# Two attentions in one kernel: products in two blocks, another order on VectorE, adjacency on ScalarE

**Profiler page.** One profiled execution on the slowest core, in us unless ns is written; L12 is line 12 of the kernel. 1 busy time (PEld: TensorE's weight loads), 2 busy tenths in 40 slices (PEclk: granted clock), 3 DMA queues, 4 the chain that ended last, 5 costly groups with the idle time before them and its releaser, 6 DMA issues.

```text
span 3126.7 us, 75383 instructions
## 1 busy us (share of the span) xinstructions
PE 3013.9 (96%) x27909; PEld 2052.0 (66%) x27909; DVE 2484.9 (79%) x6763; ACT 2006.7 (64%) x3709; POOL 1672.0 (53%) x1512
## 2 busy tenths in 40 slices
PE   6999999999999989999999999999999999999994
PEld 4666666666666646666666667777777777777773
DVE  6888888888888865666666668888888888888882
ACT  4666666666566665666666647777777777777773
POOL 2555555555555544444444445666666666666664
PEclk9999999999999999999999999999999999999997
DMA  5454444444444432322232234444444444444440
GB/s 176 128 143 147 140 137 135 142 130 141 133 140 133 144 94 78 72 78 78 75 75 78 72 117 135 137 137 144 142 139 142 143 141 141 137 137 137 141 126 30
DMA packets 360385, 382.56 MB, mean 122 GB/s; under 512 B 101312, under 2 KB 268864, under 8 KB 360000
## 3 DMA queue, kind: packets, MB, share of 16 engines
q1 hardware_dynamic: 358848, 376.04, 40.1%
q10 hardware_dynamic: 1152, 1.52, 0.2%
HBM read 242.16 MB, written 118.49 MB: 115 GB/s over the span
## 4 chain that ended last, share of the span: by engine, by line
PE 74%; POOL 8%; DVE 7%; issue 7%; ACT 3%; DMA 1%; SPq 0%; POOLq 0%; DVEq 0%; ACTq 0%
PE bank_down L2300 4%; PE bank_pairs L2179 4%; PE bank_score L1581 4%; PE bank_pairs L2182 3%; PE bank_down L2579 3%; PE bank_down L2580 3%; PE bank_down L2581 3%; PE bank_score L2204 3%; PE bank_pairs L2579 3%; PE bank_pairs L2193 3%; PE bank_pairs L2581 3%; PE bank_pairs L2580 3%; PE bank_proj L2164 3%; PE bank_proj L2166 3%; PE bank_proj L2165 3%
## 5 line engine op out<-in xcount | busy, mean ns | idle before, releaser
L2529 DVE TENSOR_TENSOR f_gl<-f_act,f_gh 128x512 f16<-128x512 f32 x256 | 280.4, 1096 | 238.5 <-ACT f_act L2449 238.3
L1896 ACT ACTIVATE f_gh<-bank_pairs 128x512 f32<-128x512 f32 x512 | 304.0, 594 | 243.1 <-PE bank_pairs L2182 243.0
L2108 DVE CUSTOM_DVE_ANT_0 b_junk<-bank_score,b_mask 128x256 bf16<-128x256 f32 x1024 | 390.2, 418 | 41.9 <-issue 41.3
L1414 DVE TENSOR_TENSOR a_linked<-a_prob,a_mask 128x1024 f32<-128x1024 f32 x256 | 358.3, 1400 | 0.6 <-ACT a_prob L1209 0.6
L2000 POOL TENSOR_TENSOR f_xb<-f_gh 128x512 f32<-128x512 f32 x256 | 335.5, 1310 | 36.1 <-ACT f_gh L1896 35.9
L2444 ACT ACTIVATE f_gh<-bank_pairs,s_f_b 128x512 f16<-128x512 f32 x256 | 175.4, 685 | 246.4 <-PE bank_pairs L2581 246.4
L1984 POOL TENSOR_TENSOR b_nw_root<-b_nw_var,b_minus_halves 128x2 f32<-128x2 f32 x128 | 112.4, 878 | 402.8 <-DVE b_nw_neg_mean L2049 402.8
L1209 ACT ACTIVATE a_prob<-bank_down 128x1024 f32<-128x1024 f32 x256 | 258.9, 1011 | 106.6 <-PE bank_down L1495 100.7
L1407 DVE TENSOR_REDUCE a_neg_max<-bank_pairs 128x4 f32<-128x1024 f32 x256 | 307.2, 1200 | 1.2 <-PE bank_pairs L1508 1.2
L1902 ACT ACTIVATE bank_pairs<-bank_pairs 128x512 f32<-128x512 f32 x512 | 305.7, 597 | 0.0
L2579 PE MATMUL bank_down<-s_w,f_gh 128*128 128x256 f16 x1024 | 279.1, 273 | 2.2 <-ACT a_prob L1209 1.4
(11 more groups left out here) (279 smaller groups left out, 9398.1 us busy)
## 6 DMA issues: line engine op xcount, KB each, us to landing
qk_scratch<-a_qk SPq DMA_DIRECT2D x128, 256.0 KB, 2.2
qk_scratch<-b_qk SPq DMA_DIRECT2D x128, 256.0 KB, 2.3
a_stack_a<-qk_scratch SPq DMA_DIRECT2D x192, 128.0 KB, 2.9
a_stack_b<-qk_scratch SPq DMA_DIRECT2D x192, 128.0 KB, 2.9
first_rows<-qk_scratch SPq DMA_DIRECT2D x192, 128.0 KB, 2.8
f_gl<-qk_scratch SPq DMA_DIRECT2D x192, 128.0 KB, 2.8
a_x_sb<-x_t SPq DMA_DIRECT2D x64, 256.0 KB, 2.8
a_adj_sb<-adj_t SPq DMA_DIRECT2D x64, 256.0 KB, 2.9
```

Of the source, the lines that this page charges most:

```text
L1414: nc.vector.tensor_tensor(linked[:, k], prob[:, k], mask[:, be[1] % 2].unsqueeze(1).to_broadcast([P, 2, NT * N]), ALU.mult).then_inc(link_ ...
L1896: nc.scalar.activation(prob[:, he], score_t[s].rearrange("p t n -> p (t n)"), ACT.Exp, scale=ALPHA).then_inc(exp_done, 1)
L2108: last = nc.vector.tensor_tensor_reduce(junk[:, s, it], score[s][:, it], mask[:, i, it], -1.0, 3e38, ALU.add, ALU.min, neg_max[:, i, col:c ...
L2529: nc.vector.tensor_tensor(gl[:, bu[1] % 2, f], act32[:, f % 2], gh[:, bu[1] % 2, f], ALU.subtract).then_inc(low_done, 1)
```

**Timings so far.**

| what | value |
|---|---|
| time, median of 3 (lowest to highest) | 3130.84 us (3125.04 to 3131.06) |
| span of the profiled execution | 3126.7 us |
| TensorE matmul busy | 3013.9 us, 96% |
| VectorE busy | 2484.9 us, 79% |
| ScalarE busy | 2006.7 us, 64% |
| GpSimd busy | 1672.0 us, 53% |
| first attention, 500 to 1000 us: TensorE / VectorE / ScalarE / GpSimd | 490.45 / 433.47 / 304.11 / 267.64 us |
| second attention, 1900 to 2400 us: the same | 499.74 / 433.02 / 361.04 / 312.77 us |

**Task.**

```python
# layer 0
scores = jnp.einsum('bhid,bhjd->bhij', q, k) / np.sqrt(dh)
attn = jax.nn.softmax(scores, axis=-1)
for r in range(Wv.shape[0]):
    v_r = (src @ Wv[r] + bv[r]) ...
    mask = (adj_matrix == r)[:, None]
    out = out + jnp.einsum('bhij,bhjd->bhid', attn * mask, v_r)
x = _ln(src + out @ Wo + bo, g1, beta1)          # then the feed-forward part and a second _ln
# layer 1
e = jnp.einsum('whqd,whkd->whqk', q, k)
e = jnp.where(e >= 0, e, ALPHA * e)
attn = jax.nn.softmax(jnp.where(adj[:, None] > 0, e, NEG), axis=-1)
h = jnp.einsum('whqk,whkd->whqd', attn, v)
out = jnp.concatenate([_layernorm(h, g1, b1), features], axis=-1) @ Wffn.T
return _layernorm(out, g2, b2) + features
```

**Patch.** Both attentions issue the column-tiled products in two blocks per batch, each with all node halves of four heads; the second attention puts each half of its sums behind such a block. In the first attention `turn_sum` stands behind the products of its slot, the low parts `q_lo` and `k_lo` come one slot later and behind the maximum, `rinv` stands behind the maximum and the mask product, and `spread` is a slot later. In the second attention `linked` and `mask` are made by ScalarE, the sums are turned two slots later, and `turn_z` stands ahead of the projections in TensorE's order. No arithmetic is left out.

```diff
 # attention_first
-          "q_lo": 8, "k_lo": 10, ... "spread": 44,
+          "q_lo": 9, "k_lo": 11, ... "spread": 45,
 # attention_first, vector(): order inside a slot
-    rinv, max, masked, norm, y, stats, q_lo/k_lo, v_out
+    max, q_lo/k_lo, masked, rinv, norm, y, stats, v_out
 # attention_first, tensor(): turn_sum moved from ahead of "out" to behind the values
-                    if due_half := pair_due(t, h, "values"):
-                        bv, k = due_half
-                        c, jt = k // 2, k % 2
+                    if due_block := block_due(t, h):
+                        bv, c = due_block
...
+                        for jt in range(NT):
+                            cols = slice(jt * N, (jt + 1) * N)
+                            for term in range(3):
+                                for a in range(HQ):
...
+    def block_due(t, h):
+        for c in range(DC):
+            at = AT["values"] + 4 * c
...
 # attention_second
-          "sums0": 37, "sums1": 39, "values": 33, "evac_sums": 39, "turn_sum": 40, "rinv": 41,
+          "sums0": 37, "sums1": 41, "values0": 33, "values1": 37, "evac_sums": 42, "turn_sum": 42, "rinv": 43,
 # attention_second, scalar(), at the end of a slot
+                    if not tag and (ba := due(t, h, "linked")):
...
+                        nc.scalar.activation(linked[:, i], adjt_sb[:, i], ACT.Sign).then_inc(linked_ready, 1)
+                    if not tag and (ba := due(t, h, "mask")):
...
+                        nc.scalar.activation(mask[:, i], adj_sb[:, i], ACT.Identity, scale=-NEG, bias=neg_column[:]).then_inc(mask_ready, 1)
 # attention_second, vector()
-                    if ba := due(t, h, "linked"):
+                    if tag and (ba := due(t, h, "linked")):
-                    if ba := due(t, h, "mask"):
+                    if tag and (ba := due(t, h, "mask")):
 # attention_second, tensor(): turn_z moved from behind turn_heads to ahead of xT, q, k and v
-                    if half := half_due(t, h, "values"):
-                        bv, k = half
+                    for c in range(DC):
+                        if not (bv := due(t, h, f"values{c}")):
+                            continue
...
+                        for jt in range(NT):
+                            for a in range(HQ):
```

More of the change, by code:

```diff
@@ L967, in pair_due @@
                 return b, k
+        return None
+    def block_due(t, h):
+        for c in range(DC):
+            at = AT["values"] + 4 * c
+            b = back(t, at // H)
+            if at % H == h and exists(b):
+                return b, c
         return None
@@ L1206, in slot @@
                         act.wait_ge(scores_t_done, count(be, PAIRS, k + 1))
-                        if k % 2 == 0 and (n := after(back(be, 1), 4, k + 2)) is not None:
+                        if k % 2 == 0 and (n := after(back(be, 1), DC, k // 2 + 1)) is not None:
                             act.wait_ge(values_done, n)
@@ L1394, in slot @@
                                                 ww[:, 0].rearrange("p c n -> p (c n)")[:, cols], ALU.subtract).then_inc(ffn_low, 1)
[L1395 to L1400, removed]
                     if due_pair := pair_due(t, h, "max"):
@@ L1408, in slot @@
                                                 score[:], AX_X, ALU.max, negate=True).then_inc(max_done, 1)
+                    for j, name in enumerate(("q", "k")):
+                        if bp := due(t, h, name + "_lo"):
+                            i = bp[1] % 2
+                            dve.wait_ge(qk_high, count(bp, 2, j + 1))
+                            for c in range(DC):
+                                cols = slice(c * N, (c + 1) * N)
+                                last = nc.vector.scalar_tensor_tensor(out=qk[:, i, 2 * j + 1, cols], in0=proj[:, cols],
+                                                                      scalar=vcol[:, j, c:c + 1], in1=qk[:, i, 2 * j, cols],
+                                                                      op0=ALU.add, op1=ALU.subtract)
+                            last.then_inc(qk_low, 1)
                     if due_pair := pair_due(t, h, "masked"):
@@ L1415, in slot @@
                                                 mask[:, be[1] % 2].unsqueeze(1).to_broadcast([P, 2, NT * N]), ALU.mult).then_inc(link_done, 1)
+                    if bv := due(t, h, "rinv"):
+                        dve.wait_ge(sums_turned, count(bv, 1, 1))
+                        if (n := after(back(bv, 1), 1, 1)) is not None:
+                            dve.wait_ge(rinv_wide_ready, n)
+                        nc.vector.reciprocal(rinv[:].rearrange("p t c a -> p t a c"),
+                                             back_bank[:, 0:N].rearrange("p (t a r) -> p t a r", t=NT, a=HQ)[:, :, :, 0:DC]).then_inc(rinv_ready, 1)
                     if bv := due(t, h, "norm"):
@@ L1452, in slot @@
                         nc.vector.tensor_scalar(s["neg_mean"][:], mv[:, :, 0], -1.0, None, ALU.mult).then_inc(seed_chain, 1)
[L1453 to L1462, removed]
                     for tile in range(NT):
@@ L1467, in slot @@
                                 dve.wait_ge(ready, 3)
-                            if tile == 0 and (n := after(back(bp, RING), 4, 4)) is not None:
+                            if tile == 0 and (n := after(back(bp, RING), DC, DC)) is not None:
                                 dve.wait_ge(values_done, n)
@@ L1514, in slot @@
                         nc.tensor.matmul(back_bank[:], ones[:], odd[:], start=True, stop=True).then_inc(odd_counted, 1)
[L1515 to L1521, removed]
                     if bf := due(t, h, "out"):
@@ L1571, in slot @@
                                 pe.wait_ge(heads_out, n)
[L1572 to L1583, removed]
@@ L1584, in slot @@
-                        last.then_inc(values_done, 1)
+                        for jt in range(NT):
+                            cols = slice(jt * N, (jt + 1) * N)
+                            for term in range(3):
+                                for a in range(HQ):
+                                    pair, e = 2 * c + a // 2, a % 2
+                                    part = slice(DH * a, DH * (a + 1))
+                                    if term == 2:
+                                        last = nc.tensor.matmul(sums_t[part, 0:N], pick[:, c], prob[:, pair, e, cols],
+                                                                start=c == 0 and jt == 0, stop=c == 1 and jt == 1)
+                                    else:
+                                        col = term * D + (c * HQ + a) * DH
+                                        last = nc.tensor.matmul(heads_t[part, c], values[r4][:, jt, col:col + DH],
+                                                                (linked if term else prob)[:, pair, e, cols],
+                                                                start=jt == 0 and term == 0, stop=jt == 1 and term == 1)
@@ new lines, in slot @@
+                        last.then_inc(values_done, 1)
+                    if bv := due(t, h, "turn_sum"):
+                        pe.wait_ge(sums_out, count(bv, 1, 1))
+                        if (n := after(back(bv, 1), 1, 1)) is not None:
+                            pe.wait_ge(y_ready, n)
+                        for it in range(NT):
+                            last = nc.tensor.transpose(back_bank[:, it * P:(it + 1) * P], sums_sb[:, it * P:(it + 1) * P], ident[:])
+                        last.then_inc(sums_turned, 1)
@@ L1606, in attention_first @@
                     "k_stored1": (k_stored[1], B // 2 * 16), "v_ready": (v_ready, NT * B), "scores_t_61": (scores_t_done, PAIRS * (B - 2)),
-                    "scores_t_62": (scores_t_done, PAIRS * (B - 1)), "scores_t": (scores_t_done, PAIRS * B), "values_61": (values_done, 4 * (B - 2)),
-                    "values": (values_done, 4 * B), "max_done": (max_done, PAIRS * B), "exp_done": (exp_done, PAIRS * B), "edges_told": (edges_told, 1)}
+                    "scores_t_62": (scores_t_done, PAIRS * (B - 1)), "scores_t": (scores_t_done, PAIRS * B), "values_61": (values_done, DC * (B - 2)),
+                    "values": (values_done, DC * B), "max_done": (max_done, PAIRS * B), "exp_done": (exp_done, PAIRS * B), "edges_told": (edges_told, 1)}
         signals = {"x_loaded": (x_loaded, B // 4 * 16), "adj_loaded": (adj_loaded, B // 2 * 16), "res_loaded": (res_loaded, B // 2 * 16),
@@ L1634, in attention_second @@
           "count": 9, "any": 9, "v": 14, "v_out": 14, "zero_q": 12, "far": 10, "store_qk": 13, "mask": 15, "S": 17, "max": 17,
-          "offset": 24, "turn_max": 25, "max_rows": 26, "store_m": 26, "ST": 28, "relu": 28, "add": 29, "exp": 29, "halved": 31, "sums0": 37, "sums1": 39, "values": 33, "res": 45,
-          "evac": 40, "evac_sums": 39, "turn_sum": 40, "rinv": 41, "turn_heads": 43, "hs": 43, "stats0": 44, "z1": 45, "turn_z": 46, "hh": 46, "hl": 47,
```

(45 more changed lines are left out.)

12 lines of the change are left out of this document (7 added, 5 removed).

**Predicted.** TensorE was taken to bound both attentions. With block savings counted, 3131 us plus 32 (first attention) and 12 (second) gave about 3175; 3170 us was predicted, range 3095 to 3220.

**After the run.** New time over old: 1.0244, so slower.

| | before | after |
|---|---|---|
| time, median (lowest to highest) | 3128.26 us (3125.04 to 3131.06) | 3204.92 us (3202.74 to 3207.56) |
| span of the profiled execution | 3126.7 us | 3203.2 us |
| TensorE / VectorE / ScalarE / GpSimd busy | 3013.9 / 2484.9 / 2006.7 / 1672.0 us | 2976.5 / 2372.6 / 2078.2 / 1664.7 us |

The changed kernel is slower: ratio 1.0244, 95% interval 1.023 to 1.0259, about 77 us. TensorE's records show 37 us less of busy time in a span that is 76.5 us longer. How much of the 37 us is real is open, since some products are missing from the later trace: from 1900 us on, line 2205 has 316 products for 501 weight loads, and the same line before the change 497 for 497. The question is what TensorE waits for.

The account below looks back on a forecast made before the run.

Parts of the forecast that it names:

- Fewer entries into column-tiled blocks save about 0.4 us a batch and attention: Both attentions, TensorE: two blocks fewer per batch, about 0.2 us each, save 51 us over 64 batches and two attentions.
- the late reciprocal delays the exponential, and TensorE loses 0.5 us a batch net: First attention: TensorE waits 0.9 us a batch for ScalarE's exponential; after 0.4 us saved, 32 us lost in all.
- turning the normalised heads early costs a wait of 0.6 us, 0.2 net, 12 us: Second attention: transposes ahead of the values projection wait for ScalarE about 0.6 us a batch against 0.4 saved, 12 us lost.
- First and last batches have no neighbours to wait for: Ends of the batch sequence: no such waits there, so 3170 us was taken for a sum of about 3175.
- Moving the adjacency to ScalarE gives nothing: Second attention: adjacency operations leave VectorE, for which TensorE did not wait, so no time was credited.

**Why the prediction was right about the sign, and where its steps missed.**

The prediction was 3170 us, slower, with a range of 3095 to 3220; measured were 3204.92 us against 3128.26. The sign and the range held, but the loss was 77 us where the sum had 44, and three steps failed.

- **Fewer entries into column-tiled blocks save about 0.4 us a batch and attention.** The entries that TensorE's weight loads waited at were halved, 182 to 89 between 200 and 1000 us in the first attention. There the saving shows only in the new order: with four blocks and the rest of the change a batch took 18.97 us, with merged blocks 17.99. In the old order merging raised it from 17.54 to 18.36. In the second attention a kernel without the two new waits had a period of 18.88 us against 19.07 before, 0.19 us saved. That kernel had one half of its sums in a block of its own, so it entered three blocks a batch and not two: one entry fewer than before, at which the loads waited 0.21 us. So the price of 0.2 us an entry agrees, though that kernel differs from the one before in more than the entry. Two blocks a batch without the new waits were not tried.
- **First attention: the late reciprocal delays the exponential, and TensorE loses 0.5 us a batch net.** The chain came as described: ScalarE idled 3.24 us for the reciprocal and TensorE waited 0.48 us for the exponential in the batch looked at. The net loss was 0.45 us a batch, 29 us between the first and the last output product, against 32 predicted. That these agree is in part luck: the wait for the exponential was 0.42 us a batch and not 0.9, and a second wait, for the low part of the heads, which the prediction did not have, grew from 0.33 to 0.68 us. The step behind it, that without this wait the saving would remain, was wrong. With sums and reciprocal early again both waits vanished and the period fell only from 17.99 to 17.88 us, since TensorE then waited 33.6 us in 45 batches (200 to 1000 us) for VectorE's mask product. The merged block puts 2.73 us of products, where 1.43 stood, between VectorE's last mask product and the next batch's first score product, on which VectorE sits idle 1.6 us. From the start of that block to the score product it is now 4.49 us, where it was 3.19. That this placing is the limit is read from the trace; a kernel with the block behind the score product was not tried.
- **Second attention: turning the normalised heads early costs a wait of 0.6 us, 0.2 net, 12 us.** The wait was there: in the batch looked at the turning came 0.62 us behind the score product ahead of it, where 0.22 would do. But the loss was 33 us. Two terms were wrong. One was left out: the slot that gave up its values block became shorter than the chain from its own additions through ScalarE's exponential and relu to the next slot's additions, and TensorE waited for the relu; moving the block into that slot gave 0.23 us a batch, net of the entry that it added. The other was put down to the wrong place: the turning is late because VectorE's statistics stand behind a maximum that waits for a score product. With the statistics ahead of it the wait went, and 0.43 us a batch with it. With the turning put back where it stood, the kernel got 16.6 us slower, 3221.57 us, as the output product then waited 25.9/48 = 0.54 us a batch for the low part of the heads; so TensorE's order was not what hurt.
- **First and last batches have no neighbours to wait for.** Wrong in sign: filling took 10.7 us more. The low parts of q and k now stand behind VectorE's preparation of the weights, and TensorE's first wait for them was 6.51 us against 2.06. VectorE stood idle 4.00 us ahead of that preparation, for a transfer. Over the first 160 us TensorE's waits for the low parts rose from 8.2 to 20.1 us. Putting them back alone, beside merged blocks with early sums, brought the first output product forward by 6.6 us, but made each batch 0.48 us longer.
- **Moving the adjacency to ScalarE gives nothing.** Held: with it back on VectorE the kernel took 3207.27 us.

The predicted loss of 44 us thus had 32 us for the first attention, where 29 came, 12 for the second, where 33 came, and nothing for the filling, where 11 came.

**The main cause.** The blocks that TensorE saved were paid back as waits, because merging blocks and changing orders moved work inside engines that run in order and had little slack. In the second attention this is shown by runs: filling the short slot gave 0.23 us a batch, taking the statistics ahead of the maximum 0.43 us, and both together 0.67 us, which is the 0.48 us lost and 0.19 us more. In the first attention the runs show that the late reciprocal alone is worth 0.11 us of the 0.45, that merged blocks cost 0.82 us with the orders of before, and that the new orders cost 1.43 us with four blocks. Once the reciprocal is out of the way, the limit that the trace shows is a loop: from VectorE's last mask product of a batch 4.49 us of TensorE's products lead to the next batch's first score product, and VectorE waits for that one with its maximum and all that follows. That mask product is 0.84 us longer there than where GpSimd was idle; what this costs in the period was not tested. Whether some order with two blocks gets below 17.54 us there stays open; the best tried was 17.88.

**What to carry to other kernels.**

Before merging or moving blocks of products in a pipelined kernel, follow the loop through the other engine: how much TensorE work now stands between that engine's last product and the one it waits for next, and does the slot that lost the block still outlast the shortest chain of the other engines. A wait that the trace shows is only the first limit; take from the rows what the second would be before counting on the whole gain. In an engine that runs in order, an operation with a long tail of consumers belongs ahead of one that must itself wait, as here 0.43 us a batch for one line moved.

**What was not expected of the hardware.**

VectorE and GpSimd slow each other here. With sums and reciprocal early, VectorE's mask product took 1.21 us at 617.92, where GpSimd was idle, and 2.05 us where it began at 621.44 while GpSimd's sum ran from 621.14 to 622.41; GpSimd's next operation, of 1.28 us in the changed kernel (626.81), then took 2.26 us, from 622.37 to 624.63, while the mask product lasted to 623.49. The later one behaves as if it began when the earlier ended: 622.41 + 1.21 = 623.62 and 623.49 + 1.28 = 624.77, each within 0.14 us of what was measured. This delay stood right in front of TensorE's 0.75 us wait. The Trainium skill, page "SBUF — State Buffer", section "SBUF: two separate sides", says that of a VectorE instruction with two inputs in SBUF and a GpSimd instruction that reads SBUF the one that starts first holds their shared ports for its whole length, and the other is blocked; these rows agree.

TensorE's granted clock fell during the long first wait. In the changed kernel TensorE stood idle for 6.51 us up to 16.93; the granted clock was 1.00 until 14 us and 0.50, the lower of its two levels (1.2 GHz), from 15 to 24 us. Before the change, with a wait of 2.06 us in that place, it stayed at 1.00 from 10 to 22 us. The cost shows in the projection of the values: at 0.50 one 128x512 product began every 0.43 us (21.96 to 23.67), before the change one every 0.22 us (17.50 to 18.58). The products right behind the wait, of the projection of k, began every 0.21 us in both kernels, at a granted 0.50 and at 1.00; why those at 1.00 were no faster is not shown.
